# Reordering the first two tiles of a fused attention block: half of tile 0's queries behind tile 1's keys, tile 0's values ahead of its scores

## Chip, cores and metric

The kernel runs on all 8 cores of one Trainium2 chip, and no core waits for another. Times are device microseconds (us) of the slowest core.

## The reference, cut to what matters

One transformer block on x of shape (4, 1024, 512). The attention is between the 16 heads of one token, so a token needs no other token, and the softmax is over 16 values.

```python
q = (x @ Wq.T + bq).reshape(B, S, H, D)      # x is already layer-normalised; H = 16, D = 32
k = (x @ Wk.T + bk).reshape(B, S, H, D)
v = (x @ Wv.T + bv).reshape(B, S, H, D)
...                                           # rope with tables that depend on the position alone:
...                                           # q and k of one token turn alike, their product stays
qk = jnp.einsum('bshd,bstd->bsht', q, k) / jnp.sqrt(jnp.float32(D))
att = jax.nn.softmax(qk, axis=-1)
out = jnp.einsum('bsht,bstd->bshd', att, v)
out = jnp.swapaxes(out, 1, 2).reshape(B, S, E)
x = x + out @ Wo.T + bo
x = x + layernorm(x) @ binarize(weight).T + bias   # sign of the weight, times the mean of |weight| of its row
```

## The kernel before

Each core has 512 tokens in 4 tiles (t = 0 to 3) of 128 tokens by 512 features. Every engine has its own hand-written list of steps, run strictly in order; semaphores hold a step back until what it reads is there and what it overwrites has been read. So the order of the work is the order of the calls in these lists.

To keep fp32 accuracy a product is three faster ones. Each weight (`k`, `q`, `v`, `o`) is split into a rounded part `w_hi` (ScalarE, `split_hi`, L233) and a remainder `w_lo` (VectorE, `split_lo`, L149), each in two halves of 128x1024, and so is the transposed input `xT` (`xT_high` L261 on ScalarE, `xT_low` L516 on VectorE). TensorE then does hi*hi and lo*hi (`by_high`, L701, 8 matmuls for a tile) and hi*lo (`by_low`, L705, 4 matmuls). Since the weights arrive late, the first keys and queries of tile 0 are made without a split, from the loaded weight itself (`as_is`, L728): 4 chunks, of which each is two matmul records in the trace. Tile 0 arrives transposed and its products are scaled afterwards by its 1/deviation (`scaled`, L270, ScalarE).

The path of one tile through the first half of the kernel:

- VectorE takes statistics (`stats1`, L473 to L478), GpSimd raises the variance to the power -1/2 (`rstd1`, L377, and the shift, L381). Tile 1 is normalised by VectorE (`normal1`, L491), tiles 2 and 3 by ScalarE (`normal1`, L239).
- TensorE transposes the normalised x (`x_T`, L764 into `t_ps`), ScalarE and VectorE split it (`xT_high`, `xT_low`).
- TensorE makes keys, queries and values (`key`, `query`, `value`). VectorE turns keys and queries round in blocks of 32x32 (`keys_T` L546, `queries_T` L538). GpSimd adds the bias (`key_bias`, `query_bias`, L391), and the biased keys are laid out block-diagonally by ScalarE (`keys_diagonal`, L280).
- TensorE makes the `scores` (L807). VectorE takes their `maxima` (L563) and subtracts them (`shifted`, L572), ScalarE takes the exponent (L291), VectorE sums, divides and turns them round, ScalarE lays the result out, TensorE does `attend` (L822).

In the second half TensorE goes through `out_project`, `y_T` and `ffn` of the four tiles. There is one buffer for turned keys (`k_raw`), one for turned queries (`q_raw`) and one for biased keys (`kT`): `keys_T(t)` waits for `key_bias(t-1)`, and `key_bias(t)` for `keys_diagonal(t-1)`.

Of the kernel before, what the change touches and what calls it, by code (L numbers as in the profile page):

```python
# [32 lines left out]
def build(nc, turned, second, x, res, wq, wk, wv, wo, wf, bv, bo, fb, out, v_mem):  # L33
    with ExitStack() as ctx:
# [56 lines left out]
        q_ps, k_ps, v_ps = [b1, b3, b3, b2], [b0, b2, b2, b1], [b0, b1, b0, b3]  # L91
# [54 lines left out]
        def split_lo(eng, n, part=0):  # L146
            at = SPLITS[n][part]
            eng.wait_ge(w_hi_done[n], part + 1)
            eng.tensor_tensor(w_lo[n][:, at], stage[n][:, at], w_hi[n][:, at].bitcast(F32),  # L149
                              ALU.subtract).then_inc(w_lo_done[n], 1)  # L150
# [68 lines left out]
        def _(act):  # L219
# [6 lines left out]
            def split_hi(n, part=0):  # L226
                at = SPLITS[n][part]
                if n == "k":
                    act.wait_ge(w_ld[n][2 * part], 16)
                    act.wait_ge(w_ld[n][2 * part + 1], 16)  # L230
                else:
                    act.wait_ge(w_ld[n][part if n != "o" else 0], 16)
                act.activation(w_hi[n][:, at], stage[n][:, at], ACT.Copy).then_inc(w_hi_done[n], 1)  # L233

            def normal1(t):
                act.wait_ge(shift1_done[t], 1)
                if t >= 2:
                    act.wait_ge(xT_tr, t - 1)
                act.activation(xn[t % 2][:], x_in[t][:], ACT.Identity, bias=column(stat1[t], SHIFT),  # L239
                               scale=column(stat1[t], RSTD)).then_inc(xn_done[t], 1)  # L240
# [11 lines left out]
            def xT_high(t):  # L252
                if t == 0:
                    act.wait_ge(x_raw_done, 1)
                else:
                    act.wait_ge(xT_tr, t + 1)
                if t >= 2:
                    act.wait_ge(q_mm, t - 1)
                    act.wait_ge(k_mm, t - 1)
                    act.wait_ge(v_mm, t - 1)  # L260
                act.activation(xT_hi[t % 2], x_raw[:] if t == 0 else t_ps[:], ACT.Copy).then_inc(xT_hi_done, 1)  # L261
# [4 lines left out]
            def scaled(dst, ps, mm, done):  # L266

                act.wait_ge(mm, 1)
                act.wait_ge(pow1_done[0], 1)
                act.activation(dst[:], ps[0][:], ACT.Identity, scale=column(stat1[0], RSTD)).then_inc(done, 1)  # L270
# [53 lines left out]
            split_hi("k", 0)  # L324
            split_hi("k", 1)
            scaled(k_scaled, k_ps, k_mm, k_scaled_done)
            split_hi("q", 0)
            xT_high(1)
            split_hi("q", 1)
            scaled(q_scaled, q_ps, q_mm, q_scaled_done)  # L330
            split_hi("v", 0)
            keys_diagonal(0)
            split_hi("v", 1)
            keys_diagonal(1)
            normal1(2)
            xT_high(2)
            exponent(0)
            load_res(0)
# [33 lines left out]
        @block.gpsimd  # L372
        def _(pool):
            def rstd1(t, shift=True):
                pool.wait_ge(half_done, 1)
                pool.wait_ge(var1_done[t], 1)
                pool.tensor_tensor(column(stat1[t], RSTD), column(stat1[t], VAR_EPS), minus_half[:],  # L377
                                   ALU.pow).then_inc(pow1_done[t], 1)
                if shift:
                    pool.wait_ge(pow1_done[t], 1)  # L380
                    pool.tensor_tensor(column(stat1[t], SHIFT), column(stat1[t], RSTD), column(stat1[t], NEG_MEAN),  # L381
                                       ALU.mult).then_inc(shift1_done[t], 1)

            def rstd2(t):
                pool.wait_ge(var2_done, t + 1)
                pool.tensor_tensor(column(stat2[t], RSTD), column(stat2[t], VAR_EPS), minus_half[:],
                                   ALU.pow).then_inc(pow2_done, 1)

            def biased(dst, src, at):

                return pool.tensor_tensor(dst[:].rearrange("p (n h) -> p n h", h=H),  # L391
                                          src[:].rearrange("p (h n) -> p n h", h=H),
                                          small[:, at].unsqueeze(1).broadcast_to([P, 32, H]), ALU.add)

            def key_bias(t):
                pool.wait_ge(k_turned, t + 1)
                if t == 0:
                    pool.wait_ge(x_in_ld[1], 16)
                else:
                    pool.wait_ge(k_diag_done, t)  # L400
                biased(kT, k_raw, BK).then_inc(kT_done, 1)

            def query_bias(t):
                pool.wait_ge(q_turned, t + 1)
                if t >= 2:
                    pool.wait_ge(s_mm, t - 1)
                biased(qT[t % 2], q_raw, BQ).then_inc(qT_done, 1)

            def abs_sum():
                w_abs = stage["f"]  # L410
                pool.wait_ge(abs_done, 1)
                pool.tensor_tensor(w_abs[:, HEAD], w_abs[:, HEAD], w_abs[:, TAIL], ALU.add).then_inc(sum_half, 1)

            def abs_sum_rest():
                w_abs = stage["f"]
                pool.wait_ge(sum_half, 1)
                pool.tensor_tensor(chunk(w_abs, 0), chunk(w_abs, 0), chunk(w_abs, 1), ALU.add).then_inc(sum_done, 1)

            def residual(t):
                pool.wait_ge(x_res_ld[t], 16)  # L420
                if t == 0:
                    pool.wait_ge(bo_ld, 16)
                pool.tensor_tensor(x_res[t][:], x_res[t][:], bo_row[:], ALU.add).then_inc(res_done, 1)  # L423

            def add_fb(t):
                pool.wait_ge(x1_done, t + 1)
                if t == 0:
                    pool.wait_ge(fb_ld, 16)
                pool.tensor_tensor(x1_fb[t][:], x1[t][:], fb_row[:], ALU.add).then_inc(x1_fb_done, 1)

            pool.memset(minus_half[:], -0.5).then_inc(half_done, 1)
            zeros(pool, k_diag[0], k_zeroed[0])
            zeros(pool, k_diag[1], k_zeroed[1])
            rstd1(1, shift=False)
            rstd1(0, shift=False)
            key_bias(0)
            query_bias(0)
            rstd1(2)
            key_bias(1)
            query_bias(1)  # L440
            rstd1(3)
            zeros(pool, p_diag[0], p_zeroed[0])
            key_bias(2)
            query_bias(2)
            key_bias(3)
            query_bias(3)
            abs_sum()
            abs_sum_rest()
            residual(0)
            residual(1)  # L450
            residual(2)
            residual(3)
            add_fb(0)
            rstd2(0)
            add_fb(1)
            rstd2(1)
            add_fb(2)
            rstd2(2)
            add_fb(3)
            rstd2(3)  # L460
            finish(pool, 0)
            finish(pool, 1)
            finish(pool, 2)

        @block.vector
        def _(dve):
# [153 lines left out]
            x_centred()  # L620
            xT_low(0)
            stats1(1)
            split_lo(dve, "k", 0)
            variance()
            normal1(1)
            split_lo(dve, "k", 1)
            keys_T(0)
            split_lo(dve, "q", 0)
            xT_low(1)
            split_lo(dve, "q", 1)  # L630
            queries_T(0)
            stats1(2)
            keys_T(1)
            split_lo(dve, "v", 0)
            queries_T(1)
            split_lo(dve, "v", 1)
            stats1(3)
            maxima(0)
            shifted(0)
# [58 lines left out]
        def _(pe):  # L698
# [40 lines left out]
                by_high(dst, xT_lo[t % 2], w_hi[n], chunks)  # L739

            def hi_lo(dst, t, n, chunks, done):
                pe.wait_ge(w_lo_done[n], PARTS[n])
                by_low(dst, xT_hi[t % 2], n, chunks, done)

            def query(t):
# [1 line left out]
                product(q_ps[t], xT_hi[t % 2], xT_lo[t % 2], "q", xT_lo_done, t + 1, q_mm)  # L747

            def key(t):
                pe.wait_ge(xT_hi_done, t + 1)  # L750
                product(k_ps[t], xT_hi[t % 2], xT_lo[t % 2], "k", xT_lo_done, t + 1, k_mm)

# [115 lines left out]
            as_is(k_ps[0], "k", 1, k_mm)  # L868
            x_T(1)
            as_is(q_ps[0], "q", 0)  # L870
            as_is(q_ps[0], "q", 1, q_mm)
            hi_hi(k_ps[1], 1, "k", ALL, True)
            lo_hi(k_ps[1], 1, "k", ALL)
            hi_lo(k_ps[1], 1, "k", ALL, k_mm)
            hi_hi(q_ps[1], 1, "q", ALL, True)
            lo_hi(q_ps[1], 1, "q", ALL)
            hi_lo(q_ps[1], 1, "q", ALL, q_mm)
            scores(0)
            pe.wait_ge(k_turned, 1)
            value(0)  # L880
            scores(1)
            x_T(2)
            pe.wait_ge(q_turned, 1)
            value(1)
            pe.wait_ge(k_turned, 2)
            key(2)
            x_T(3)
# [93 lines left out]
```

## Time and profile before

| | |
|---|---|
| three runs | 81.91, 89.63, 90.3 us (median 89.63) |
| the profiled execution's own time | 81.84 us |
| its span, from the first to the last instruction, on the slowest core (core 4) | 79.7 us |
| the other cores' spans | 78.9 to 79.6 us |
| TensorE (matmul) busy | 73.7 us, 92% |
| VectorE busy | 62.2 us, 78% |
| ScalarE busy | 47.0 us, 59% |
| GpSimd busy | 44.6 us, 56% |
| granted TensorE clock | full (2.4 GHz) in all 40 slices of core 4 |

The profiled execution takes 81.84 us for a span of 79.7 us, so 2.1 us lie around the span. All rows are of core 4. PE is TensorE, DVE VectorE, ACT ScalarE, POOL GpSimd. A row such as `28.03 2.10 PE L701 ... x8` is 8 instructions from 28.03 on that took 2.10 us together.

### The profile page before, as it was taken

How to read it: one execution, taken by the hardware profiler on the slowest of the kernel's cores; microseconds unless marked ns; L12 is line 12 of the kernel's file. 1: busy time of each engine (PE TensorE's matmuls, PEld its weight loads, DVE VectorE, ACT ScalarE, POOL GpSimd, SP SyncE). 2: the span in 40 equal slices, each digit the busy share in tenths (PEclk: the TensorE clock that was granted, in tenths of full speed). 3: DMA queues.
4: the chain of work that ended last, by engine and by line, in shares of the span. 5: the costliest groups of instructions: out<-in, count | busy, mean ns of one | idle time of the engine just before them, and what ended most of it. 6: DMA issues, size and time to landing. Idle time of an engine off the chain costs nothing.

```text
span 79.7 us, 1480 instructions; the slowest of 8 cores (78.9 to 79.7 us)
## 1 busy us (share of the span) xinstructions
PE 73.7 (92%) x546; PEld 56.6 (71%) x546; DVE 62.2 (78%) x108; ACT 47.0 (59%) x69; POOL 44.6 (56%) x39
## 2 busy tenths in 40 slices
PE   4999795999999999999999999999999999999930
PEld 4995524368767687787877788877757888778920
DVE  3506298999869969979999968599999776987480
ACT  6107355959919657999998585982776353333000
POOL 7910054664999950025071707999996744847530
PEclk9999999999999999999999999999999999999999
DMA  0798999991698747299902939231600000003324
GB/s 1 229 203 217 309 294 313 312 340 59 169 279 271 321 138 98 99 75 289 234 26 48 215 62 307 34 132 23 107 2 0 8 0 0 0 0 120 143 100 163
DMA packets 12582, 11.44 MB, mean 143 GB/s; under 512 B 8736, under 2 KB 8992, under 8 KB 12320
## 3 DMA queue, kind: packets, MB, share of 16 engines
q1 hardware_dynamic: 11712, 9.78, 43.8%
q10 hardware_dynamic: 864, 1.57, 9.1%
q8 instruction: 4, 0.07, 0.4%
q14 instruction: 2, 0.02, 0.1%
HBM read 9.26 MB, written 2.10 MB: 142 GB/s over the span
## 4 chain that ended last, share of the span: by engine, by line
PE 69%; DVE 12%; DMA 9%; issue 2%; POOL 2%; SPq 2%; ACT 1%; DVEq 0%; POOLq 0%
PE b L701 29%; PE b L705 14%; DMA beside<-in_second 9%; PE s_ps L807 5%; PE b L841 4%; PE b L837 4%; PE b L728 4%; PE t_ps L764 3%; DVE wq_lo L602 2%; POOL stat L377 2%; PE s_ps L822 1%; DVE stage_v L615 1%; DVE s_ps L572 1%; PE o_ps L764 1%; PE o_ps L822 1%
## 5 line engine op out<-in xcount | busy, mean ns | idle before, releaser
L391 POOL TENSOR_TENSOR kT<-k_raw,beside 128x512 f32<-128x512 f32 x4 | 7.3, 1813 | 10.1 <-DVE k_raw L546 10.1
L391 POOL TENSOR_TENSOR qT<-q_raw,beside 128x512 f32<-128x512 f32 x4 | 7.3, 1831 | 8.2 <-DVE q_raw L538 8.2
L280 ACT ACTIVATE p_diag<-probT 32x512 f32<-32x512 f32 x16 | 10.1, 629 | 2.8 <-DVE probT L596 2.6
L280 ACT ACTIVATE k_diag<-kT 32x512 f32<-32x512 f32 x16 | 10.1, 629 | 2.3 <-POOL kT L391 1.8
L701 PE MATMUL b<-wo_hi,oT 128*128 128x512 f32 x32 | 8.5, 407 | 0.0
L701 PE MATMUL b<-wv_hi,xT 128*128 128x512 f32 x32 | 8.3, 400 | 0.0
L377 POOL TENSOR_TENSOR stat<-stat,minus_half 128x1 f32<-128x1 f32 x4 | 4.1, 1044 | 6.5 <-DVE stat L478 6.5
L701 PEld LDWEIGHTS b<-wv_hi,xT 128*128 128x128 f32 x32 | 5.8, 188 | 1.5 <-issue 0.2
L701 PEld LDWEIGHTS b<-wo_hi,oT 128*128 128x128 f32 x32 | 5.7, 188 | 1.7 <-issue 0.6
L701 PE MATMUL b<-wk_hi,xT 128*128 128x512 f32 x24 | 6.5, 412 | 0.0
L701 PE MATMUL b<-wq_hi,xT 128*128 128x512 f32 x24 | 6.3, 402 | 0.0
L701 PEld LDWEIGHTS b<-wk_hi,xT 128*128 128x128 f32 x24 | 4.5, 188 | 1.5 <-issue 0.5
L158 POOL TENSOR_TENSOR stage_v<-stage_v,x_res 128x512 f32<-128x512 f32 x3 | 3.9, 1293 | 2.5 <-DVE stage_v L615 2.5
L701 PEld LDWEIGHTS b<-wq_hi,xT 128*128 128x128 f32 x24 | 4.4, 188 | 1.1 <-issue 0.2
L423 POOL TENSOR_TENSOR x_res<-x_res,bo_row 128x512 f32<-128x512 f32 x4 | 5.0, 1290 | 0.0
L718 PE MATMUL b<-two_over_e 128*128 128x128 f32 x20 | 4.0, 371 | 1.1 <-DVE two_over_e L618 1.1
L837 PE MATMUL b<-w_sign,yT 128*128 128x512 f32 (+2 forms) x20 | 4.9, 368 | 0.0
L841 PE MATMUL b<-w_sign,yT 128*128 128x512 f32 (+2 forms) x20 | 4.8, 360 | 0.0
L615 DVE SCALAR_TENSOR_TENSOR stage_v<-b,stat,alpha 128x512 f32<-128x512 f32 (+2 forms) x5 | 3.2, 642 | 1.7 <-PE b L841 1.7
L705 PE MATMUL b<-wo_lo,oT 128*128 128x512 f32 x16 | 4.4, 395 | 0.0
L807 PEld LDWEIGHTS s_ps<-k_diag,qT 128*32 128x32 f32 x128 | 3.3, 109 | 1.5 <-POOL qT L391 0.8
L705 PE MATMUL b<-wv_lo,xT 128*128 128x512 f32 x16 | 4.4, 395 | 0.0
(108 smaller groups left out, 173.4 us busy)
## 6 DMA issues: line engine op xcount, KB each, us to landing
stage_k<-in_wk SPq DMA_DIRECT2D x4, 256.0 KB, 6.1
stage_q<-in_wq SPq DMA_DIRECT2D x2, 512.0 KB, 9.7
stage_v<-in_wv SPq DMA_DIRECT2D x2, 512.0 KB, 11.8
stage_q<-in_wf SPq DMA_DIRECT2D x1, 1024.0 KB, 8.1
stage_k<-in_wo SPq DMA_DIRECT2D x1, 1024.0 KB, 11.2
x_res<-in_res ACTq DMA_DIRECT2D x4, 256.0 KB, 4.7
v_t<-v_mem SPq DMA_DIRECT2D x4, 256.0 KB, 4.6
out<-stage_v SPq DMA_DIRECT2D x3, 256.0 KB, 2.0
```

The costliest lines, as they stand in the source:

```text
L158: eng.tensor_tensor(y[t][:, part], y[t][:, part], x1_fb[t][:, part], ALU.add).then_inc(out_done[t + nth], 1)
L280: last = act.activation(dst[t % 2][quad, r * E:(r + 1) * E], src[quad, :], ACT.Copy)
L377: pool.tensor_tensor(column(stat1[t], RSTD), column(stat1[t], VAR_EPS), minus_half[:], ALU.pow).then_inc(pow1_done[t], 1)
L391: return pool.tensor_tensor(dst[:].rearrange("p (n h) -> p n h", h=H), src[:].rearrange("p (h n) -> p n h", h=H), small[:, at].unsqueeze(1 ...
L423: pool.tensor_tensor(x_res[t][:], x_res[t][:], bo_row[:], ALU.add).then_inc(res_done, 1)
L615: dve.scalar_tensor_tensor(y[t][:, part], src[:, part], column(stat2[t], RSTD), alpha2[:, part], ALU.mult, ALU.mult).then_inc(y_done, 1)
L701: pe.matmul(dst[:], cols(x_part, c), chunk(w, c), start=(first and c == 0), stop=False)
L705: last = pe.matmul(dst[:], cols(hi, c), chunk(w_lo[n], c), start=False, stop=(c == KC - 1))
L718: pe.matmul(cols(b3, 0), two_over_e[:], two_over_e[:], start=True, stop=True)
L807: last = pe.matmul(cols(s_ps[t % 2], m)[32 * j:32 * j + 32].rearrange("p (r n) -> p r n", r=QD), qT[t % 2][:, pair], k_diag[t % 2][:].rear ...
L837: pe.matmul(dst[:, part], cols(yT_hi[t % 2], c), chunk(w_sign, c)[:, part], start=(c == 0), stop=False)
L841: last = pe.matmul(dst[:, part], cols(yT_lo[t % 2], c), chunk(w_sign, c)[:, part], start=False, stop=(c == KC - 1))
```

## The change

It moves steps in the lists of four engines, and computes two chunks of one product in another way.

- TensorE: the last two chunks (`BACK`) of tile 0's queries are made from the split weights, in 6 matmuls, after tile 1's keys, instead of as they are. `value(0)` comes before `scores(0)`, and `scores(1)` after `value(1)`.
- VectorE: both halves of each weight's `split_lo` stand together; `variance` and `normal1(1)` come ahead of all of them, `xT_low(1)` ahead of `keys_T(0)`, `keys_T(1)` ahead of `queries_T(0)`, and both halves of v ahead of `stats1(2)`.
- ScalarE: `xT_high(1)` is ahead of the q halves, both v halves are ahead of `scaled` of the queries, and `normal1(2)` is ahead of `keys_diagonal(1)`.
- GpSimd: `key_bias(1)` is ahead of `rstd1(2)`.

```diff
@@ scalar
             scaled(k_scaled, k_ps, k_mm, k_scaled_done)
+            xT_high(1)
             split_hi("q", 0)
-            xT_high(1)
             split_hi("q", 1)
+            split_hi("v", 0)
+            split_hi("v", 1)
             scaled(q_scaled, q_ps, q_mm, q_scaled_done)
-            split_hi("v", 0)
             keys_diagonal(0)
-            split_hi("v", 1)
+            normal1(2)
             keys_diagonal(1)
-            normal1(2)
             xT_high(2)
@@ gpsimd
             query_bias(0)
+            key_bias(1)
             rstd1(2)
-            key_bias(1)
             query_bias(1)
@@ tensor
             def hi_lo(dst, t, n, chunks, done):
-                pe.wait_ge(w_lo_done[n], PARTS[n])
+                pe.wait_ge(w_lo_done[n], 1 if n == "q" and chunks == BACK else PARTS[n])
                 by_low(dst, xT_hi[t % 2], n, chunks, done)
...
             as_is(q_ps[0], "q", 0)
-            as_is(q_ps[0], "q", 1, q_mm)
-            hi_hi(k_ps[1], 1, "k", ALL, True)
-            lo_hi(k_ps[1], 1, "k", ALL)
-            hi_lo(k_ps[1], 1, "k", ALL, k_mm)
+            key(1)
+            hi_hi(q_ps[0], 0, "q", BACK)
+            lo_hi(q_ps[0], 0, "q", BACK)
+            hi_lo(q_ps[0], 0, "q", BACK, q_mm)
             hi_hi(q_ps[1], 1, "q", ALL, True)
             lo_hi(q_ps[1], 1, "q", ALL)
             hi_lo(q_ps[1], 1, "q", ALL, q_mm)
-            scores(0)
             pe.wait_ge(k_turned, 1)
             value(0)
-            scores(1)
+            scores(0)
             x_T(2)
             pe.wait_ge(q_turned, 1)
             value(1)
+            scores(1)
             pe.wait_ge(k_turned, 2)
             key(2)
```

TensorE from the transposes of tile 1 to the first matmuls of tile 2's keys, before; `b<-stage_q,x_raw` is `as_is` of tile 0's queries, `b<-wv_hi` a `value`, `s_ps` the scores (buffer number = tile).

```order
L764 MATMUL t_ps<-beside,xn1 128x128 x4
L728 MATMUL b1<-stage_q,x_raw 128x512 x4
L701 MATMUL b2<-wk_hi,xT1 128x512 x8
L705 MATMUL b2<-wk_lo,xT1 128x512 x4
L701 MATMUL b3<-wq_hi,xT1 128x512 x8
L705 MATMUL b3<-wq_lo,xT1 128x512 x4
L807 MATMUL s_ps0<-k_diag0,qT0 32x128 x16
L701 MATMUL b0<-wv_hi,xT0 128x512 x8
L705 MATMUL b0<-wv_lo,xT0 128x512 x4
L807 MATMUL s_ps1<-k_diag1,qT1 32x128 x16
L764 MATMUL t_ps<-beside,xn0 128x128 x4
L701 MATMUL b1<-wv_hi,xT1 128x512 x8
```

The same stretch of TensorE now.

```order
L728 MATMUL b1<-stage_q,x_raw 128x512 x2
L701 MATMUL b2<-wk_hi,xT1 128x512 x8
L705 MATMUL b2<-wk_lo,xT1 128x512 x4
L701 MATMUL b1<-wq_hi,xT0 128x512 x4
L705 MATMUL b1<-wq_lo,xT0 128x512 x2
L701 MATMUL b3<-wq_hi,xT1 128x512 x8
L705 MATMUL b3<-wq_lo,xT1 128x512 x4
L701 MATMUL b0<-wv_hi,xT0 128x512 x8
L705 MATMUL b0<-wv_lo,xT0 128x512 x4
L813 MATMUL s_ps0<-k_diag0,qT0 32x128 x16
L770 MATMUL t_ps<-beside,xn0 128x128 x4
```

Two of the four unsplit chunks have become six split matmuls behind tile 1's keys, `scores(0)` has moved behind `value(0)`, and `scores(1)`, which stood ahead of the transposes of tile 2 (`t_ps<-beside,xn0`), is no longer in this stretch.

VectorE from the statistics of tile 1 to those of tile 2, as one piece of the difference (`k_raw` is written by `keys_T`, `q_raw` by `queries_T`; `x_res1` and `x_res2` hold tile 0's scaled keys and queries, `b2` is tile 1's keys).

```order
-L149 TENSOR_TENSOR wk_lo<-stage_k,wk_hi 128x1024
 L511 TENSOR_SCALAR stat10<-o_ps 128x1
 L491 TENSOR_SCALAR xn1<-beside,stat11 128x512
-L149 TENSOR_TENSOR wk_lo<-stage_k,wk_hi 128x1024
+L149 TENSOR_TENSOR wk_lo<-stage_k,wk_hi 128x1024 x2
+L516 TENSOR_TENSOR xT1<-t_ps,xT1 128x512
 L546 STREAM_TRANSPOSE k_raw<-x_res1 128x512
-L149 TENSOR_TENSOR wq_lo<-stage_q,wq_hi 128x1024
-L516 TENSOR_TENSOR xT1<-t_ps,xT1 128x512
-L149 TENSOR_TENSOR wq_lo<-stage_q,wq_hi 128x1024
+L149 TENSOR_TENSOR wq_lo<-stage_q,wq_hi 128x1024 x2
+L546 STREAM_TRANSPOSE k_raw<-b2 128x512
```

`normal1(1)` (L491) no longer has a half of k ahead of it, and three operations instead of one stand between it and the first turned keys.

GpSimd around the biases of the first two tiles, as one piece of the difference (`stat12` is tile 2's statistics, which `normal1(2)` on ScalarE waits for).

```order
 L391 TENSOR_TENSOR kT<-k_raw,beside 128x512
 L391 TENSOR_TENSOR qT0<-q_raw,beside 128x512
+L391 TENSOR_TENSOR kT<-k_raw,beside 128x512
 L377 TENSOR_TENSOR stat12<-stat12,minus_half 128x1
 L381 TENSOR_TENSOR stat12<-stat12 128x1
-L391 TENSOR_TENSOR kT<-k_raw,beside 128x512
 L391 TENSOR_TENSOR qT1<-q_raw,beside 128x512
```

The two operations on tile 2's statistics now stand behind the second key bias.

## Rows read from the trace of the kernel before

**Rows 1.** The page, busy time and share of each engine.

```profile
PE 73.7 (92%) x546; PEld 56.6 (71%) x546; DVE 62.2 (78%) x108; ACT 47.0 (59%) x69; POOL 44.6 (56%) x39
```

**Rows 2.** Chain of waits in order of time: start us, us, what.

```profile
10.83 1.40 POOL stat L377
...
12.86 0.65 PE t_ps L764 x4
13.51 3.44 PE b L728 x8
16.95 1.87 PE b L701 x8
```

**Rows 3.** TensorE in order of time: start us, us, what, idle before it.

```profile
26.61 1.08 PE L807 MATMUL s_ps<-k_diag,qT 128*32 128x128 f32 x32
27.62 0.66 PE L764 MATMUL t_ps<-beside,xn 128*128 128x128 f32 x4
28.03 2.10 PE L701 MATMUL b<-wv_hi,xT 128*128 128x512 f32 x8
...
30.90 2.03 PE L701 MATMUL b<-wk_hi,xT 128*128 128x512 f32 x8
...
42.60 1.08 PE L807 MATMUL s_ps<-k_diag,qT 128*32 128x128 f32 x32
```

**Rows 4.** VectorE in order of time, around the splits.

```profile
10.60 1.22 DVE L149 TENSOR_TENSOR wk_lo<-stage_k,wk_hi 128x1024 fp32r<-128x1024 f32 x1
...
12.26 0.55 DVE L491 TENSOR_SCALAR xn<-beside,stat 128x512 f32<-128x512 f32 x1 [0.38 <-POOL stat L377]
12.72 1.22 DVE L149 TENSOR_TENSOR wk_lo<-stage_k,wk_hi 128x1024 fp32r<-128x1024 f32 x1
13.85 0.70 DVE L546 STREAM_TRANSPOSE k_raw<-x_res 128x512 f32<-128x512 f32 x1
...
16.34 1.96 DVE L149 TENSOR_TENSOR wq_lo<-stage_q,wq_hi 128x1024 fp32r<-128x1024 f32 x1
...
19.89 0.70 DVE L546 STREAM_TRANSPOSE k_raw<-b 128x512 f32<-128x512 f32 x1
20.52 1.18 DVE L149 TENSOR_TENSOR wv_lo<-stage_v,wv_hi 128x1024 fp32r<-128x1024 f32 x1
...
23.23 1.73 DVE L149 TENSOR_TENSOR wv_lo<-stage_v,wv_hi 128x1024 fp32r<-128x1024 f32 x1
```

**Rows 5.** GpSimd in order of time.

```profile
14.64 2.59 POOL L391 TENSOR_TENSOR kT<-k_raw,beside 128x512 f32<-128x512 f32 x1 [1.80 <-DVE k_raw L546]
...
22.33 1.54 POOL L391 TENSOR_TENSOR kT<-k_raw,beside 128x512 f32<-128x512 f32 x1
23.83 2.57 POOL L391 TENSOR_TENSOR qT<-q_raw,beside 128x512 f32<-128x512 f32 x1
26.35 0.56 POOL L377 TENSOR_TENSOR stat<-stat,minus_half 128x1 f32<-128x1 f32 x1
26.99 0.19 POOL L381 TENSOR_TENSOR stat<-stat 128x1 f32<-128x1 f32 x1
...
40.43 1.60 POOL L391 TENSOR_TENSOR qT<-q_raw,beside 128x512 f32<-128x512 f32 x1 [3.41 <-DVE q_raw L538]
```

**Rows 6.** Issue of wv's two parts by SyncE, and the second's time to landing.

```profile
5.17 1.33 SPq L168 DMA_DIRECT2D stage_v<-in_wv  x2
...
stage_v<-in_wv SPq DMA_DIRECT2D x1, 512.0 KB, 12.2
```

**Rows 7.** ScalarE, tile 2's normalisation.

```profile
26.49 0.81 ACT L239 ACTIVATE xn<-x_in,stat 128x512 f32<-128x512 f32 x1
```

**Rows 8.** VectorE in order of time, from the second maxima on.

```profile
29.55 0.68 DVE L563 TENSOR_REDUCE mx<-s_ps 128x32 f32<-128x512 f32 x1
...
35.94 0.69 DVE L516 TENSOR_TENSOR xT<-t_ps,xT 128x512 fp32r<-128x512 f32 x1 [0.56 <-ACT xT L261]
...
39.65 0.71 DVE L538 STREAM_TRANSPOSE q_raw<-b 128x512 f32<-128x512 f32 x1
```

More of the change, by code:

```diff
@@ L622, in _ @@
             stats1(1)
-            split_lo(dve, "k", 0)
             variance()
             normal1(1)
+            split_lo(dve, "k", 0)
             split_lo(dve, "k", 1)
+            xT_low(1)
             keys_T(0)
+            split_lo(dve, "q", 1)
             split_lo(dve, "q", 0)
-            xT_low(1)
-            split_lo(dve, "q", 1)
+            keys_T(1)
             queries_T(0)
+            split_lo(dve, "v", 0)
+            split_lo(dve, "v", 1)
             stats1(2)
-            keys_T(1)
-            split_lo(dve, "v", 0)
             queries_T(1)
-            split_lo(dve, "v", 1)
             stats1(3)
@@ L749, in key @@
             def key(t):
+                if t == 1:
+                    hi_hi(k_ps[t], t, "k", ALL, True)
+                    lo_hi(k_ps[t], t, "k", ALL)
+                    hi_lo(k_ps[t], t, "k", ALL, k_mm)
+                    return
                 pe.wait_ge(xT_hi_done, t + 1)
```

## The prediction, made before the changed kernel was run

> **What bounds the kernel now.** I read the page's busy shares first, then the chain of waits, then each engine in order of time. TensorE is busy 73.7 of 79.7 us [rows 1]. From tile 1's transposes at 12.86 us on [rows 2] its records follow each other without a gap worth naming until past the second half's start; the last real gap ends there, and it belongs to a chain that the reader should see in the rows: GpSimd's power of tile 1's variance, 1.40 us from 10.83 [rows 2], then VectorE's normalisation at 12.26 [rows 4], then TensorE at 12.86. So until the end two things count: TensorE's own work, and any new wait put into its list. A wait that takes hold there comes out at the end in full, since nothing behind it idles. VectorE is the second bound: between 29.55 and 39.65 us it idles only 0.56 us [rows 8], and GpSimd's third query bias, which hangs on its end, is done at 40.43 + 1.60 = 42.03, only 0.57 us before TensorE's third scores at 42.60 [rows 5, 3].
>
> All sums are against the profiled execution, 81.84 us, which agrees with the lowest of the three runs (81.91) and not with their median of 89.63. My number is meant for executions like those. A measurement of this kernel can tell about 2%, here 1.6 us, from no change.
>
> **What VectorE and GpSimd do to each other.** This carries most of the sum. The second q half of `split_lo` starts at 16.34 and takes 1.96 us instead of 1.22; it ends 1.07 us after the key bias on GpSimd, which ran from 14.64 to 17.23 [rows 4, 5]. The second v half starts at 23.23, while a key bias runs until 23.87, and ends at 24.96, 1.09 us later; the query bias that GpSimd started at 23.83 ends at 26.40, 1.44 us after that split, with a duration of 2.57 instead of 1.54 to 1.60. So a split and a GpSimd operation take turns: the waiting one needs 1.07 us (split) or 1.44 us (bias) from the other's end.
>
> **Gain 1: an earlier normalisation of tile 1.** The power at 10.83 took 1.40 us under the k half of 10.60 to 11.82 [rows 2, 4]; the same operation alone takes 0.56 [rows 5]. The change takes the split away from it. Bounds: no gain, or 1.40 - 0.56 = 0.84. I take 0.84, because the turn-taking explains just this excess: `normal1(1)` at 11.42, TensorE's transposes at 12.86 - 0.84 = 12.02.
>
> **Gain 2: cheaper chunks.** As they are, four chunks take 3.44 us [rows 2], so two take 1.72. Six split matmuls at 1.87/8 = 0.234 take 1.40. Gain 0.32.
>
> **The start of TensorE's list.** Transposes end at 12.67, two chunks at 14.39, tile 1's keys (12 x 0.234) at 17.2. Four of the six query matmuls end at 18.1, where the q half is needed (below: 18.14, so no wait), six at 18.6, tile 1's queries at 21.4. Before, this point lay at 22.55: TensorE is 1.15 us ahead, the two gains.
>
> **VectorE and GpSimd behind it.** The k halves start at 11.88 and 13.01 (step 1.13, as from 12.72 to 13.85 [rows 4]). `xT_low(1)` starts at 14.14 and takes a step of 0.6, `keys_T(0)` ends at 15.44. GpSimd's key bias runs from 15.53 (0.09 behind, as at 14.64) for 1.54 to 17.07. The q half that is now first in VectorE's list meets it and ends at 17.07 + 1.07 = 18.14, the other at about 19.3. (Should it get ahead of the bias, at 15.4, it ends at 16.6, the bias at 18.1 and the other half at 19.2: nearly the same.) `keys_T(1)` starts at 19.20 and `queries_T(0)` at 19.83, ending 20.53. ScalarE now has both v halves ahead of `scaled`, and the second part of wv, issued near 5.9, lands 12.2 later at 18.1 [rows 6]; its split takes about 1.0 us and the scaling 0.7: the scaled queries are ready at 19.8, just in time. The first v half starts at 20.46 and ends at 21.68. GpSimd's query bias, released at 20.6, waits under it and ends at 21.68 + 1.44 = 23.1. The second v half ends at 23.1 + 1.07 = 24.2, and the key bias, waiting in turn, at 24.2 + 1.44 = 25.6. Only then, in GpSimd's list, come tile 2's power and shift: from 26.35 to 26.99 + 0.19 is 0.83 [rows 5], so 26.4. ScalarE's `normal1(2)` takes 0.81 [rows 7], and 0.05 later, at **27.3**, TensorE can transpose tile 2.
>
> **Loss 1: TensorE arrives early and waits.** `value(0)` starts at 21.4, needs the second v half for its last four matmuls (24.2 instead of 23.3) and ends at 25.1; `scores(0)` takes 1.01 (26.61 to 27.62 [rows 3]) and ends near 26.1. It then idles 1.1 to 1.2 us until 27.3. That is 0.3 earlier than before (27.62), but `scores(1)`, 1.01 us, used to be done by then and now stands behind `value(1)`. So tile 2's keys start at 27.3 + 0.41 + 2.87 + 1.01 = 31.6 instead of 30.90 [rows 3]: **+0.7**. The 1.15 us gained in front are spent in this wait. Queued behind it is all of TensorE's list. `keys_diagonal(1)`, now behind `normal1(2)` on ScalarE, runs from 27.2 to 29.8 and is ready before `scores(1)` at 30.6.
>
> **Loss 2: VectorE gets its second scores later still.** `maxima(1)` started at 29.55 [rows 8]. It now needs scores that end at 27.3 + 0.41 + 2.87 + 1.08 = 31.66, so it starts at 31.7: +2.13. Its list from there to `queries_T(2)` at 39.65 is 10.1 us with 0.56 of idle time, for ScalarE's high part of tile 3's x. That part does not come earlier relative to the rest, because ScalarE's magnitudes ahead of it wait for `signs` in the same VectorE stretch. So GpSimd's third query bias ends at 42.03 + 2.13 = 44.16. TensorE started scores 0.21 us after such a release (26.40 to 26.61), so `scores(2)` starts at 44.4 instead of 42.60: **+1.8**. Its own delay of 0.7 is covered by this, and 1.1 us is idle time ahead of `scores(2)`. Bounds: 0.7 if the lag vanishes on the way, 2.3 if nothing of it is covered by the 0.57 us of room. I take 1.8, which is made of rows.
>
> Behind that TensorE is as full as before and VectorE has gaps again, so the delay stays what it is. The move of the weight loads (wf and wo are issued once both q halves are split, 1.0 us later) is free: `signs` and the split of o come 2 us later themselves.
>
> **Sum.** 81.84 + 1.8 = **83.6 us**, 2.2% slower.
>
> A rule of the Trainium skill bears on the turn-taking. The row shows alternation: split, bias, split [rows 4, 5]. The page "SBUF — State Buffer", section "Who interferes with whom", says that a VectorE instruction with two SBUF inputs and a GpSimd instruction that reads SBUF exclude each other, and that the one which issues first has the port for its whole length. The trace agrees. By that rule two splits back to back could also keep GpSimd out for both; then the query bias would end at 22.8 + 1.44 = 24.3, the key bias at 25.8, and tile 2's transposes would start at 27.5, 0.2 us later than in the sum.
>
> **The rivals.**
>
> *The early lag is all there is (82.5 us).* Loss 1 holds, but VectorE makes up its 2.1 us before `queries_T(2)`. Against: the stretch has only 0.56 us of idle time [rows 8]. For: that idle time and the waits of splits for GpSimd may shrink when the engines meet in another order. Chance 0.22.
>
> *TensorE never waits (80.7 us, not slower).* Gains 1 and 2 stay, 81.84 - 1.15. It needs tile 2's normalised x by 26.1, where `scores(0)` ends; it decides whether GpSimd's power of tile 2 can start by 24.5 instead of 25.6. The place is the two biases ahead of it; were they not held back by the v halves (about 2 x 1.1 us), it would. Against: they were held back wherever they met a split. If it falls short by less than 0.5 us, the time is 81 to 81.5. Chance 0.12 together.
>
> *Gain 1 is empty (84.5 us).* The power keeps its 1.40 us, everything in VectorE's list starts 0.84 later, and so do tile 2's transposes: 83.6 + 0.84. Against: 0.56 us wherever it ran alone [rows 5]. Chance 0.14.
>
> *The forecast, 83.0 to 84.1.* Chance 0.52.
>
> **Numbers.** The range takes in the early-lag rival at its low side and the empty gain at its high side: 82.2 to 84.8, which leaves the never-waiting case out. Against 2% of 81.84 (limit 83.5) I give slower what lies above it: 0.35 of the 0.52, and 0.14, so 0.49. Faster by over 2% would need 80.2, below what even the unhindered case gives: 0.03. Within 2%: 0.48. For the forecast's case alone the range is 83.0 to 84.1.
>
> **What the new profile would show.** Gain 1: a power of about 0.56 us and transposes of tile 1 near 12.0. Loss 1: a gap of about 1 us ahead of tile 2's transposes, ended by ScalarE's normalisation, which waited for GpSimd. Loss 2: a gap of about 1 us ahead of `scores(2)`, ended by GpSimd's query bias. What would make me wrong is a v half that ends before 22 us, or a VectorE list that runs `queries_T(2)` before 41 us.

## The result, and the profile after

| | before | changed |
|---|---|---|
| runs compared | 81.91, 81.95 us | 83.81, 83.96, 84.67 us |
| median of all runs | 85.79 us (4 runs) | 84.31 us (4 runs) |
| ratio, 95% interval | | 1.028 (1.0225 to 1.0335) |
| spans of the profiled execution | 78.9 to 79.7 us | 80.7 to 82.6 us |

The change makes the kernel 2.8% slower. In many executions of every kernel here some cores had a lower granted clock and took several us longer, so the median of all runs says nothing of the change, and the experiments below are compared by the **typical core**: the median span of all cores whose mean granted clock was above 0.985 of full, against the same for the kernel before, which ran beside it.

The rows of before are of core 4, so I read core 4 after as well (span 82.4 us; the slowest was core 5). First TensorE in order of time, its columns as in [rows 3].

```profile
11.74 0.60 PE L770 MATMUL t_ps<-beside,xn 128*128 128x128 f32 x4
12.71 1.96 PE L728 MATMUL b<-stage_q,x_raw 128*128 128x512 f32 x4 [0.37 <-DMA stage_q<-in_wq]
14.10 2.43 PE L701 MATMUL b<-wk_hi,xT 128*128 128x512 f32 x8
...
17.30 1.10 PE L701 MATMUL b<-wq_hi,xT 128*128 128x512 f32 x4
...
18.70 2.03 PE L701 MATMUL b<-wq_hi,xT 128*128 128x512 f32 x8
...
21.50 2.02 PE L701 MATMUL b<-wv_hi,xT 128*128 128x512 f32 x8
24.86 1.20 PE L705 MATMUL b<-wv_lo,xT 128*128 128x512 f32 x4 [1.34 <-DVE wv_lo L149]
25.99 1.08 PE L813 MATMUL s_ps<-k_diag,qT 128*32 128x128 f32 x32
27.90 0.65 PE L770 MATMUL t_ps<-beside,xn 128*128 128x128 f32 x4 [0.83 <-ACT xn L239]
...
31.29 1.08 PE L813 MATMUL s_ps<-k_diag,qT 128*32 128x128 f32 x32
32.30 2.13 PE L701 MATMUL b<-wk_hi,xT 128*128 128x512 f32 x8
...
44.92 1.08 PE L813 MATMUL s_ps<-k_diag,qT 128*32 128x128 f32 x32 [0.74 <-POOL qT L391]
...
78.13 0.61 PE L847 MATMUL b<-w_sign,yT 128*128 128x128 f32 x4
```

And six more rows of the kernel before, five of TensorE beside those of [rows 3] and the start of tile 1's statistics on VectorE.

```profile
13.35 3.60 PE L728 MATMUL b<-stage_q,x_raw 128*128 128x512 f32 x8
16.39 2.43 PE L701 MATMUL b<-wk_hi,xT 128*128 128x512 f32 x8
...
22.48 1.08 PE L807 MATMUL s_ps<-k_diag,qT 128*32 128x128 f32 x32
...
25.46 1.10 PE L705 MATMUL b<-wv_lo,xT 128*128 128x512 f32 x4
...
75.84 0.61 PE L841 MATMUL b<-w_sign,yT 128*128 128x128 f32 x4
```

```profile
9.52 0.69 DVE L473 BATCH_NORM_STATS2 stat<-beside 128x6 f32<-128x512 f32 x1 [1.63 <-DMA beside<-in_second]
```

TensorE starts tile 0's values at 21.50, where it started tile 0's scores at 22.48 before: 1.0 us early on this core. Then it waits three times: 1.34 us for the second v half, 0.83 us for tile 2's normalised x, 0.74 us for the third query bias. The other cores have the same three waits, of 0.49 to 0.97, 0.83 to 0.85 and 0.71 to 0.74 us. Tile 2's keys start at 32.30 instead of 30.90 and the third scores at 44.92 instead of 42.60 [rows 3]. Its last matmuls start at 78.13 instead of 75.84: the 2.3 us of the third scores stay to the end.

Now VectorE and GpSimd of the same core; they answer to [rows 4, 5, 8].

```profile
8.86 0.69 DVE L473 BATCH_NORM_STATS2 stat<-beside 128x6 f32<-128x512 f32 x1 [0.46 <-DMA beside<-in_second]
...
10.75 0.55 DVE L491 TENSOR_SCALAR xn<-beside,stat 128x512 f32<-128x512 f32 x1 [0.38 <-POOL stat L377]
...
18.59 0.70 DVE L546 STREAM_TRANSPOSE k_raw<-b 128x512 f32<-128x512 f32 x1
20.46 0.71 DVE L538 STREAM_TRANSPOSE q_raw<-x_res 128x512 f32<-128x512 f32 x1 [1.17 <-ACT x_res L270]
21.10 3.71 DVE L149 TENSOR_TENSOR wv_lo<-stage_v,wv_hi 128x1024 fp32r<-128x1024 f32 x2
...
30.95 0.69 DVE L516 TENSOR_TENSOR xT<-t_ps,xT 128x512 fp32r<-128x512 f32 x1 [1.24 <-ACT xT L261]
32.43 0.69 DVE L563 TENSOR_REDUCE mx<-s_ps 128x32 f32<-128x512 f32 x1 [0.80 <-PE s_ps L813]
...
42.55 0.70 DVE L538 STREAM_TRANSPOSE q_raw<-b 128x512 f32<-128x512 f32 x1
```

```profile
10.16 1.17 POOL L377 TENSOR_TENSOR stat<-stat,minus_half 128x1 f32<-128x1 f32 x2 [5.85 <-DVE stat L478]
...
21.25 2.47 POOL L391 TENSOR_TENSOR qT<-q_raw,beside 128x512 f32<-128x512 f32 x1 [4.81 <-DVE q_raw L538]
23.67 2.56 POOL L391 TENSOR_TENSOR kT<-k_raw,beside 128x512 f32<-128x512 f32 x1
26.18 0.55 POOL L377 TENSOR_TENSOR stat<-stat,minus_half 128x1 f32<-128x1 f32 x1
...
43.33 1.54 POOL L391 TENSOR_TENSOR qT<-q_raw,beside 128x512 f32<-128x512 f32 x1 [3.40 <-DVE q_raw L538]
```

The two powers at 10.16 take 1.17 us together. The two v halves take 3.71 us, and the biases between and behind them 2.47 and 2.56: the turn-taking of the forecast. Why the wait ahead of tile 2's transposes is 0.83 us or little more on every core can be read here: both sides start from the end of the second v half, at 24.81. TensorE then does the last value matmuls and the first scores and is free at 27.07; the key bias, the power, the shift and ScalarE's normalisation end only at 27.85 (last row of the next fence). So whatever holds up the v halves comes through to tile 2 in full. From the second maxima to the third turned queries VectorE again needs 10.1 us (32.43 to 42.55).

One row the forecast did not have. On ScalarE the scaling of tile 0's queries stands behind a v half whose transfer landed at 18.8 us.

```profile
18.80 1.06 ACT L233 ACTIVATE wv_hi<-stage_v 128x1024 fp32r<-128x1024 f32 x1 [1.30 <-DMA stage_v<-in_wv]
19.76 0.67 ACT L270 ACTIVATE x_res<-b,stat 128x512 f32<-128x512 f32 x1
...
27.04 0.81 ACT L239 ACTIVATE xn<-x_in,stat 128x512 f32<-128x512 f32 x1 [4.17 <-POOL stat L381]
```

VectorE waited 1.17 us for the scaled queries and turned the queries at 20.46 instead of the forecast 19.83.

### The profile page after: what moved, and what is told of

Read it like the earlier page. It is cut to its first block, busy times and chain, and to the rows that moved or that the text cites. A ratio compares the mean times of both kernels' runs of the same rounds, so it can differ in the third digit from the quotient of the medians.

```text
span 82.6 us, 1484 instructions; the slowest of 8 cores (80.7 to 82.6 us)
## 1 busy us (share of the span) xinstructions
PE 73.6 (89%) x548; PEld 56.6 (69%) x548; DVE 62.7 (76%) x108; ACT 47.4 (57%) x69; POOL 42.5 (52%) x39
## 4 chain that ended last, share of the span: by engine, by line
PE 53%; DMA 12%; DVE 11%; POOL 8%; issue 7%; SPq 3%; ACT 3%; ACTq 0%; DVEq 0%
PE b L701 20%; DMA stage_q<-in_wq 12%; PE b L705 10%; PE b L847 4%; PE b L843 4%; POOL qT L391 4%; PE s_ps L813 4%; PE o_ps L828 3%; POOL kT L391 3%; PE b L728 2%; SPq L191 2%; PE t_ps L770 2%; DVE wo_lo L149 2%; DVE q_raw L538 2%; DVE den L579 1%
## 5 line engine op out<-in xcount | busy, mean ns | idle before, releaser
L280 ACT ACTIVATE k_diag<-kT 32x512 f32<-32x512 f32 x16 | 10.1, 629 | 0.5 <-issue 0.4
L701 PE MATMUL b<-wq_hi,xT 128*128 128x512 f32 x28 | 7.4, 401 | 0.0
L701 PEld LDWEIGHTS b<-wq_hi,xT 128*128 128x128 f32 x28 | 5.1, 188 | 1.3 <-DVE k_raw L546 0.2
L377 POOL TENSOR_TENSOR stat<-stat,minus_half 128x1 f32<-128x1 f32 x4 | 2.2, 570 | 5.9 <-DVE stat L511 5.9
L813 PE MATMUL s_ps<-k_diag,qT 128*32 128x128 f32 x128 | 4.3, 276 | 0.7 <-POOL qT L391 0.7
L728 PE MATMUL b<-stage_k,x_raw 128*128 128x512 f32 x8 | 4.2, 628 | 0.5 <-DMA stage_k<-in_wk 0.5
```

The lines of the kernel that those rows point to most:

```text
L280: last = act.activation(dst[t % 2][quad, r * E:(r + 1) * E], src[quad, :], ACT.Copy)
L701: pe.matmul(dst[:], cols(x_part, c), chunk(w, c), start=(first and c == 0), stop=False)
L728: last = pe.matmul(dst[:], cols(x_raw, c), chunk(stage[n], c), start=(c == 0), stop=(c == KC - 1))
L813: last = pe.matmul(cols(s_ps[t % 2], m)[32 * j:32 * j + 32].rearrange("p (r n) -> p r n", r=QD), qT[t % 2][:, pair], k_diag[t % 2][:].rear ...
```

## The experiments

All times are us. "Typical core" is against the kernel before that ran beside it; the kernels were measured in four groups. The changed kernel's +2.1 is from the third; in its first measurement it was 81.4 against 79.15, +2.25. So a difference of 0.1 to 0.2 us between rows of different groups says nothing.

| kernel | runs compared | typical core, kernel / before | difference |
|---|---|---|---|
| changed, again | none | 81.15 / 79.05 | +2.1 |
| stats_early | 82.22, 82.06 | 79.6 / 79.0 | +0.6 |
| maxima_later | 83.41, 83.11, 82.96 | 80.4 / 79.0 | +1.4 |
| queries_as_is | 85.61, 84.6 | 81.3 / 79.0 | +2.3 |
| normal_first | 81.71, 82.31 | 78.9 / 79.0 | -0.1 |
| both | 82.58, 82.05; ratio 0.995 (0.987 to 1.003) | 79.8 / 79.4 | +0.4 |
| scores_behind | 83.41, 84.09, 83.73; ratio 1.012 (1.005 to 1.019) | 81.0 / 79.4 | +1.6 |
| behind_late | 82.96 to 83.48 (4); ratio 1.006 (1.001 to 1.012) | 80.2 / 79.4 | +0.8 |
| bias_first | 81.6 to 82.67 (4); ratio 0.992 (0.986 to 0.998) | 79.4 / 79.4 | 0.0 |
| high_first | 82.19 | 79.6 / 79.05 | +0.55 |
| scaled_ahead | none | 80.7 / 79.1 | +1.6 |
| both_scaled | 82.98 | 79.5 / 79.1 | +0.4 |

**Where the second scores stand.** One move in the kernel before:

```diff
-            scores(1)
             x_T(2)
             pe.wait_ge(q_turned, 1)
             value(1)
+            scores(1)
```

> The kernel before with one move: the second scores behind the second values on TensorE, nothing else. Theory 1 (the loss comes from where the second scores stand, against a VectorE list without slack): tile 2's transposes wait about 0.7 us for the normalised x, which was ready only just in time, the second maxima start 2.1 us later, the third scores wait for GpSimd's third query bias, and the whole loses about 1.7 us: 83.5 us, nearly the whole loss of the change. Rival (the loss comes from the splits and biases that the change put in a row): under 0.5 us lost, 82.2 us.

The typical core lost 1.6 us, where the change loses 2.1. The waits, on the slowest core of its profile:

```profile
28.48 0.66 PE L764 MATMUL t_ps<-beside,xn 128*128 128x128 f32 x4 [1.16 <-ACT xn L239]
...
45.48 1.08 PE L807 MATMUL s_ps<-k_diag,qT 128*32 128x128 f32 x32 [0.73 <-POOL qT L391]
```

The same two waits as in the changed kernel, with none of its moves on VectorE, ScalarE or GpSimd; over the eight cores they are 0.18 to 1.16 and 0.71 to 0.74 us. The rival (the row of splits and biases is the cause) falls as the main one. By whole runs the loss is only 1.2%, or about 1.0 us, less than the expected 1.7: in the runs compared the slowest core of the kernel before was itself late (80.1 to 81.1 us against a typical 79.4).

With the second maxima moved behind the turned probabilities as well:

> The kernel before with the second scores behind the second values and the second maxima moved later on VectorE. Theory 1: the wait ahead of the third scores goes, the wait ahead of tile 2's transposes stays: 0.7 us lost against the kernel before, 82.5 us. Rival: as without the maxima move, 83.5 us.

+0.8, as expected: half of the 1.6 us was VectorE's lag. On its slowest core the wait ahead of tile 2's transposes (0.83) stays and the third scores follow without one.

```profile
28.07 0.66 PE L764 MATMUL t_ps<-beside,xn 128*128 128x128 f32 x4 [0.83 <-ACT xn L239]
...
44.30 1.08 PE L807 MATMUL s_ps<-k_diag,qT 128*32 128x128 f32 x32
```

**The same two losses in the changed kernel.** Tile 2's statistics early:

```diff
@@ vector
             keys_T(1)
+            stats1(2)
             queries_T(0)
             split_lo(dve, "v", 0)
             split_lo(dve, "v", 1)
-            stats1(2)
@@ gpsimd
+            rstd1(2)
             query_bias(0)
             key_bias(1)
-            rstd1(2)
```

> The changed kernel with tile 2's statistics moved ahead of tile 0's turned queries on VectorE, where it idles 1.26 us, and tile 2's power and shift moved ahead of the first query bias on GpSimd. Theory 1 (the gap of 0.84 us ahead of tile 2's transposes is the price of the power standing behind two biases): the gap vanishes, the second maxima start about 0.9 us earlier, and since VectorE's list up to the third query bias has no slack, the whole gains 0.8 to 0.95 us: 83.1 us where the changed kernel has 84.0. Rival (the gap only moves: the second scores or the third wait for something else, such as the key bias of tile 1): under 0.3 us gained.

More than expected: +0.6 instead of +2.1, so 1.5 us won instead of 0.8 to 0.95. The transposes follow the first scores without a wait, and the wait for the second v half is gone too, for a reason in the last section. The third scores still wait.

```profile
24.56 1.08 PE L813 MATMUL s_ps<-k_diag,qT 128*32 128x128 f32 x32 [0.23 <-POOL qT L391]
25.57 0.66 PE L770 MATMUL t_ps<-beside,xn 128*128 128x128 f32 x4
...
42.59 1.08 PE L813 MATMUL s_ps<-k_diag,qT 128*32 128x128 f32 x32 [0.75 <-POOL qT L391]
```

The second maxima later:

```diff
             xT_low(2)
-            maxima(1)
             denominators(0)
-            shifted(1)
             signs()
             normalize(0)
             value_bias(1)
             probs_T(0)
+            maxima(1)
+            shifted(1)
             keys_T(2)
```

> The changed kernel with the second maxima and their subtraction moved behind the first tile's sum, the signs, the division, the second values' bias and the turned probabilities on VectorE, nothing else. Theory 1 (VectorE idles 2.0 us for the second scores, and this lag alone holds back the third scores by 0.73 us): the gap ahead of the third scores vanishes, 0.7 us gained, 83.3 us where the changed kernel has 84.0. Rival (the third scores are held by something else on that path, as the key layout on ScalarE, which ends only about 1.1 us before): under 0.3 us gained.

+1.4 instead of +2.1: the 0.7 us of theory 1, and the third scores start without a wait on its slowest core (at 44.28, right behind the keys).

> The changed kernel with both repairs, tile 2's statistics early and the second maxima later. Theory 1: the two losses are separate, so the gap of 0.75 us ahead of the third scores that was left with the statistics early goes too: 81.4 us where that kernel had 82.1, level with the kernel before (81.4 to 81.9). Rival (with tile 2 on time the maxima move is worth nothing, or costs the fourth tile something): 82.1 us or more.

A half miss. Both repairs together are only 0.2 us better than the first alone, and the third scores still wait 0.67 us. The rows of its slowest core show why.

```profile
29.72 0.69 DVE L516 TENSOR_TENSOR xT<-t_ps,xT 128x512 fp32r<-128x512 f32 x1 [0.73 <-ACT xT L261]
...
40.59 0.71 DVE L538 STREAM_TRANSPOSE q_raw<-b 128x512 f32<-128x512 f32 x1
```

VectorE's full stretch begins a step earlier than I had it, at the low part of tile 2's x, which waits for ScalarE; 10.9 us later come the third turned queries. With the second scores on time, that start binds and the maxima no longer matter. Moving ScalarE's high part ahead of the second key layout:

> The changed kernel with both repairs (statistics early, second maxima later) and one more move: on ScalarE the high part of tile 2's x ahead of the second key layout. Theory 3 (with both repairs the gap of 0.7 us ahead of the third scores is left, since VectorE's list from the low part of tile 2's x to the third turned queries, 10.9 us without slack, starts only when ScalarE has got past the second key layout): the low part starts 0.7 us earlier, the gap ahead of the third scores goes, at up to 0.4 us of a new wait for the second scores; 0.3 to 0.6 us faster than with both repairs, and so as fast as the kernel before or up to 0.9% faster. Rival: the gap stays at 0.7 us, no gain.

A miss. The new wait came as expected (core 2: 0.42 us for the key layout), and the third scores followed without one, but the typical core gained nothing (+0.55, in another group, against +0.4) of the 0.3 to 0.6 us expected. One wait was traded for another.

```profile
29.04 1.08 PE L813 MATMUL s_ps<-k_diag,qT 128*32 128x128 f32 x32 [0.42 <-ACT k_diag L280]
```

**The chunks of tile 0's queries.** The last two made unsplit again behind the first two, the rest as changed:

> The changed kernel with the last two chunks of tile 0's queries made unsplit again, right behind the first two, all else as changed. Theory 2 (the cause at the root is that these queries now end 2.9 us later, behind tile 1's keys, so that VectorE waits 1.26 us for them and all behind it slides): TensorE has 0.32 us more work, but VectorE's turned queries come about 1.3 us earlier, and the whole gains 0.8 to 1.2 us: 83.0 us. Rival (tile 0's queries are early enough, the order of the splits and biases holds the rest): loses 0 to 0.3 us: 84.0 to 84.3.

Theory 2 falls: +2.3. The product is early, but `keys_T(1)` stands ahead of `queries_T(0)` in VectorE's list and waits for tile 1's keys (core 7; on the slowest, core 3, wv landed late as well): the queue passes the delay on. Over the eight cores the median start of `queries_T(0)` is 19.8, against 19.9 in the changed kernel.

```profile
19.23 0.72 DVE L546 STREAM_TRANSPOSE k_raw<-b 128x512 f32<-128x512 f32 x1 [0.82 <-PE b L705]
19.87 0.67 DVE L538 STREAM_TRANSPOSE q_raw<-x_res 128x512 f32<-128x512 f32 x1
```

**The missing 0.6 us.** One move on ScalarE in the changed kernel:

```diff
             split_hi("v", 0)
+            scaled(q_scaled, q_ps, q_mm, q_scaled_done)
             split_hi("v", 1)
-            scaled(q_scaled, q_ps, q_mm, q_scaled_done)
```

> The changed kernel with one move on ScalarE: the scaling of tile 0's queries ahead of the second v half instead of behind it. Theory 4 (the 0.6 us that the forecast missed is VectorE's wait for these scaled queries, held up in ScalarE's list behind the landing of wv): the turned queries come 0.4 to 0.7 us earlier, tile 2's transposes and the third scores follow, 0.4 to 0.7 us faster than the changed kernel, so 1.4 to 1.7 us (typical core) slower than the kernel before instead of 2.1. Rival (the turn-taking behind it holds tile 2 anyway): within 0.2 us of the changed kernel.

+1.6 instead of +2.1, so 0.5 us, as theory 4 has it, though from two groups and without a whole run to compare; VectorE turns the queries without a wait (core 2).

```profile
18.16 0.70 DVE L546 STREAM_TRANSPOSE k_raw<-b 128x512 f32<-128x512 f32 x1
18.79 0.66 DVE L538 STREAM_TRANSPOSE q_raw<-x_res 128x512 f32<-128x512 f32 x1
```

> The changed kernel with both repairs (statistics early, second maxima later) and the scaling of tile 0's queries ahead of the second v half. Theory 4: there VectorE did not wait for the scaled queries, since the statistics filled the time, so no more than 0.2 us is gained, the typical core stays 0.3 to 0.5 us behind the kernel before. Rival: 0.4 us or more gained, level with the kernel before.

+0.4 as without it, as expected: there the statistics had filled that wait.

**The gain at the start, alone.** The kernel before with `variance` and `normal1(1)` ahead of both k halves:

> The kernel before with one move: tile 1's normalisation ahead of both k halves on VectorE. The forecast took this for a gain of 0.84 us. Theory 1: the power takes 0.56 us instead of 1.40 and the transposes come up to 0.84 us earlier, but the second scores hang on GpSimd's second query bias, whose chain is not shortened: 0 to 0.3 us slower or the same, 81.9 to 82.2 us. Rival (the gain comes through): 81.1 us.

No gain (-0.1), as theory 1 had it, though not at the query bias that it named. The powers take 1.17 us instead of 2.01, the transposes start earlier, and then TensorE waits for the transfer of wq and for the second key layout (slowest core):

```profile
12.91 3.67 PE L728 MATMUL b<-stage_q,x_raw 128*128 128x512 f32 x8 [0.36 <-DMA stage_q<-in_wq]
...
26.52 1.08 PE L807 MATMUL s_ps<-k_diag,qT 128*32 128x128 f32 x32 [0.34 <-ACT k_diag L280]
```

With `key_bias(1)` ahead of `rstd1(2)` on GpSimd too:

> The kernel before with tile 1's normalisation ahead of both k halves, and the second key bias ahead of tile 2's power on GpSimd, as in the change; no other move. With the normalisation alone the 0.84 us at the start were lost again, at a wait of 0.34 us ahead of the second scores for the key layout. Theory 1: with the key bias ahead, the second v half no longer meets it, the second query bias ends 0.5 to 1.0 us earlier, and the start's gain comes through: 0.4 to 0.7 us faster than before, 81.2 us. Rival: the next transfer or split holds the second scores as before, no gain: 81.7 us.

The compared runs gave 0.8% (0.992, 0.986 to 0.998); but the typical core, which was to gain 0.4 to 0.7 us, shows no difference, so the ratio may come from the late slowest cores of the kernel before in this group (see `scores_behind`). Nor is the way there free of waits: on four of the eight cores of its profile the second scores wait 0.15 to 0.89 us for GpSimd's query bias.

The changed kernel and these two once more, side by side:

> The changed kernel itself, beside the kernel before and three others on one chip. Theory 1: 2.2 to 2.8% slower than before (the step ahead of tile 2's keys and the wait ahead of the third scores, 1.8 to 2.3 us), the two gaps of 0.84 and 0.73 us on every core. Rival: part of the 2.8% measured first was a late weight transfer on one core, then 1.5 to 2%.

> The kernel before with tile 1's normalisation ahead of both k halves, beside the same with the second key bias ahead of tile 2's power. Theory 1: within 0.4% of the kernel before. Rival: its early start comes through, 0.8 us or 1% faster.

> The kernel before with tile 1's normalisation ahead of both k halves and the second key bias ahead of tile 2's power on GpSimd. Theory 1: 0.4 to 0.9% faster than before and 0.3 to 0.6% faster than with the normalisation alone, with no wait ahead of the second scores. Rival: the 0.8% measured first was all the normalisation's, the same as that kernel beside it.

By the typical core: +2.1 for the changed kernel (its two waits are 0.83 and 0.71 us on core 2), +0.05 with the normalisation alone, -0.05 with the bias first. The 0.4 to 0.9% expected of the last did not show; whether it is any faster than before stays open.

## Why the prediction was right or wrong

The predicted 83.6 us and its range (82.2 to 84.8) were summed against 81.84, and the sum said slower by 2.2%. It came out slower by 2.8%, at 84.31 us, inside the range. As a bare time the number misled: against the median of 89.63 that stood ahead of the prediction, 83.6 reads as 6.7% faster, and the change is no gain at all. Step by step, on core 4:

- **The mechanism** of the loss held: a wait for tile 2's normalised x ahead of its transposes, the second scores behind, VectorE's full list, a wait ahead of the third scores. `scores_behind` and `behind_late` show both losses alone.
- **Gain 1** did not hold as a term. The power sped up as worked out (1.17 us for the two, 2.01 before), but TensorE was busy with the unsplit keys until 11.74 and then waited 0.37 us for wq, and `normal_first` shows that what is left is lost at later waits. That the values started at 21.50, near the forecast 21.4, is partly luck: tile 1 landed earlier in this execution, so that its statistics began at 8.86 instead of 9.52. Over the eight cores, whose statistics began as early as before (medians 8.89 and 8.85), the values start at 21.4 where the scores started at 21.8: a lead of 0.4 us, not 1.15. It did no harm to the sum, since Loss 1 spent the lead anyway. The rival "Gain 1 is empty" named 84.5 us, nearer to the result than the forecast, but by a power that would keep its 1.40 us, and that it did not.
- **Gain 2** was nearly right: from start to start the four chunks took 3.04 us before, the two chunks and the six matmuls now 1.39 + 1.40, so 0.25 instead of 0.32.
- **"The scaled queries are ready at 19.8, just in time"** is the step that failed. It took the landing of wv from one execution (18.1) and left no room; wv landed at 18.8, and the scaling, which the change had queued behind that half, made VectorE 0.63 us late (20.46 against 19.83). Tile 2's transposes came at 27.90 instead of 27.3, its keys at 32.3 instead of 31.6. So **Loss 1** was mis-sized: +1.4 instead of +0.7, 0.6 of it this wait. `scaled_ahead` wins back 0.5 us. The other cores fit roughly: on cores 0, 3 and 6 VectorE hardly waited there (under 0.15 us), and their spans grew by 1.8 to 2.1 us, near the forecast 1.8; core 4's grew by 2.7, core 5's by 3.3. Core 5, the slowest, waited 1.26 us at the same place for another transfer: wq held TensorE for 1.49 us, and the scaling followed its product.
- **Loss 2** was +1.8 in the forecast and +2.3 in the trace, since it starts from Loss 1: the second maxima began at 32.43 instead of 31.7. VectorE's stretch took 10.1 us as before. The wait ahead of the third scores was 0.74 us instead of 1.1, because TensorE itself came later to it than in the sum. One row was misread: the 0.21 us between the bias and the scores before (26.40 to 26.61) was TensorE's own work, which its row of the last value matmuls (25.46) shows until 26.56; now the third scores start 0.05 us behind the bias (44.87 to 44.92). Its start was also named too late for another case: with tile 2 on time the stretch begins at the low part of tile 2's x (`both`).
- **The turn-taking** was right in the changed kernel: the v halves took 3.71 us. The Trainium skill's rule (page "SBUF — State Buffer", section "Who interferes with whom"), by which one excludes the other for its whole length, agrees with the 2.47 and 2.56 us of the two biases.
- **The rivals**: "TensorE never waits" fell to the wait of 0.83 us, which `scores_behind` shows without any row of splits; "the early lag is all there is" fell to the 0.74 us ahead of the third scores.

## What to carry to other kernels

Where the busiest engine has no gaps, a gain in front of it is worth only what the next waits leave: here 1.0 us of lead on core 4 became three waits of 2.9 us together. A step moved later on that engine must be followed through the engine that reads its result; where that one has no slack up to its next delivery, the delay comes back, 1.6 us for one move here. And a step put behind a transfer in an in-order list takes over the scatter of that transfer's landing: in one execution VectorE waited under 0.15 us for the scaled queries on three cores, and 1.17 us on core 4, where wv landed last.

## What the runs showed of the hardware that was not expected

Two splits in a row take 3.71 us against a waiting bias in the changed kernel, but only 2.32 us in `stats_early`, on all eight cores of each profile. In `stats_early` GpSimd's tiny shift (128x1) met the first half, waited until its end, and the second half went ahead of the bias. First VectorE's row, then GpSimd's, of core 0.

```profile
20.77 2.32 DVE L149 TENSOR_TENSOR wv_lo<-stage_v,wv_hi 128x1024 fp32r<-128x1024 f32 x2
```

```profile
21.00 1.01 POOL L381 TENSOR_TENSOR stat<-stat 128x1 f32<-128x1 f32 x1
21.97 2.54 POOL L391 TENSOR_TENSOR qT<-q_raw,beside 128x512 f32<-128x512 f32 x1
```

The shift, 0.19 us elsewhere [rows 5], took 1.01 and with it GpSimd's turn; the bias got its own only after the second half. That alternation decides, whatever the size of the operation whose turn it is, is my reading of these rows; no run tested it by itself.
